# Device-memory rows ordered by partition, and the final gating's work split anew between ScalarE, POOL and VectorE

## What was changed

The two scratch tensors in device memory are addressed as `(p t)` instead of `(t p)`: row `16 p + t` holds tile `t`'s partition `p`. The constant `ids`, from which the indices of gather and scatter are computed, follows. The order of the output is as before. Of the final step, quarter 0's PSUM bank is copied by ScalarE into part of `pT`, and POOL multiplies and adds that quarter; quarter 1 is multiplied and added on VectorE.

```diff
@@ -151,6 +151,7 @@
         load_f = sb("load_f", [P, SLOTS // P, 2])
         idx_f = sb("idx_f", [CAP, NE, 6])
         idx_t = sb("idx_t", [CAP, 3, NE])
+        s2_copy = pT[:, 0:QW].rearrange("p (a b) -> p a b", a=QT)
         idx_load = sb("idx_load", [P, SLOTS // P], U32)
         idx_store = sb("idx_store", [CAP, NE], U32)
         gprob = sb("gprob", [CAP, NE])
@@ -350,7 +351,7 @@
             sp.dma_start(w2[:, :, :, :], L1_ffn_w2.rearrange("e (f p) d -> p e f d", p=P)).then_inc(moe_in, 16)
 
             sp.wait_ge(zeros_ready, 1)
-            sp.dma_start(rows_g.rearrange("(t p) d -> p t d", p=P), bc(zeros[:, :].unsqueeze(1), [P, NT, D])).then_inc(zeros_stored, 16)
+            sp.dma_start(rows_g.rearrange("(p t) d -> p t d", p=P), bc(zeros[:, :].unsqueeze(1), [P, NT, D])).then_inc(zeros_stored, 16)
             filled(sp, "comp")
             sp.dma_start(hT_room[:, :].rearrange("p (t d) -> p t d", d=D), bc(zeros[:, :].unsqueeze(1), [P, NT, D])).then_inc(v0_cleared, 16)
             sp.wait_ge(xns_ready, NQ)
@@ -361,23 +362,23 @@
                 filled(sp, f"A{t}")
             sp.dma_start(w1[:, :, :], L1_ffn_w1.rearrange("e d f -> d e f")).then_inc(moe_in, 16)
 
-            rows = rows_xn2.rearrange("(t p) w -> p t w", p=P)
+            rows = rows_xn2.rearrange("(p t) w -> p t w", p=P)
             for q in range(NQ):
                 ts = slice(QT * q, QT * q + QT)
                 sp.wait_ge(xn2_ready[q], 1)
                 sp.dma_start(rows[:, ts, :], xn2[:, ts, :]).then_inc(rows_stored, 16)
 
             sp.wait_ge(g_stored, 16 * NE)
-            growv = rows_g.rearrange("(t p) d -> p t d", p=P)
+            growv = rows_g.rearrange("(p t) d -> p t d", p=P)
             for q in range(NQ):
                 sp.dma_start(g_tok[:, QT * q:QT * q + QT, :], growv[:, QT * q:QT * q + QT, :]).then_inc(g_in[q], 16)
             outr = out_rows.rearrange("(t p) d -> p t d", p=P)
             at = 0
             for n, tiles in enumerate([QT] * (NQ - 1) + [QT // 2] * 2):
-                if n < 2:
-                    sp.wait_ge(fin_pool, n + 1)
+                if n == 0:
+                    sp.wait_ge(fin_pool, 1)
                 else:
-                    sp.wait_ge(fin_ready, n - 1)
+                    sp.wait_ge(fin_ready, n)
                 sp.dma_start(outr[:, at:at + tiles, :], x[:, at:at + tiles, :]).then_inc(out_stored, 16)
                 at += tiles
             sp.wait_ge(rows_stored, 16 * NQ)
@@ -464,10 +465,11 @@
                                             eo[:, e, :], None, bounds_check=N - 1, oob_is_err=False).then_inc(g_stored, 16)
             moved(pool, "gd1")
             pool.tensor_tensor(gns[:, 1, 6:7], gns[:, 1, 5:6], neghalf[:, 0:1], ALU.pow).then_inc(gn_rstd, 1)
-            for q in range(2):
-                moved(pool, f"s2_{q}")
-                ts = quarter(q)
-                pool.tensor_tensor(x[:, ts, :], x[:, ts, :], g_tok[:, ts, :], ALU.add).then_inc(fin_pool, 1)
+            moved(pool, "s2_0")
+            pool.wait_ge(g_in[0], 16)
+            ts = quarter(0)
+            link(pool.tensor_tensor(g_tok[:, ts, :], s2_copy[:, :, :], g_tok[:, ts, :], ALU.mult))
+            pool.tensor_tensor(x[:, ts, :], x[:, ts, :], g_tok[:, ts, :], ALU.add).then_inc(fin_pool, 1)
 
         @block.scalar
         def _(act):
@@ -698,6 +700,8 @@
             hidden_gelu(7)
             expert_silu(2)
             expert_silu(3)
+            filled(act, "s2_0")
+            act.activation(s2_copy[:, :, :], psum("s2_0")[:, :].rearrange("p (a b) -> p a b", a=QT), ACT.Copy).then_inc(bank_emptied[turn["s2_0"][0]], 1)
             act.wait_ge(norm_ready, 2)
             act.activation(yT[:, QW * 3:QW * 3 + QW], psum("y3")[:, :], ACT.Identity, bias=gns[:, 1, 11:12], scale=gns[:, 1, 7:8])\
                 .then_inc(yn3_ready, 1)
@@ -1519,9 +1523,8 @@
                 dve.wait_ge(g_in[q], 16)
                 dve.tensor_tensor(g_tok[:, ts, :], psum(name)[:, P * i0:P * i0 + P * n].rearrange("p (a b) -> p a b", a=n),
                                   g_tok[:, ts, :], ALU.mult).then_inc(bank_emptied[turn[name][0]], 1)
-                if q >= 2:
-                    moved(dve, name)
-                    dve.tensor_tensor(x[:, ts, :], x[:, ts, :], g_tok[:, ts, :], ALU.add).then_inc(fin_ready, 1)
+                moved(dve, name)
+                dve.tensor_tensor(x[:, ts, :], x[:, ts, :], g_tok[:, ts, :], ALU.add).then_inc(fin_ready, 1)
 
             for c in range(3):
                 chunk_product(0, c)
@@ -1582,7 +1585,7 @@
             norm_middle(1)
             norm_variance(1)
             norm_end(1)
-            for q in range(NQ - 1):
+            for q in range(1, NQ - 1):
                 finish(q)
             for half in range(2):
                 finish(NQ - 1, half)
@@ -1612,8 +1615,8 @@
     c["rev"][:] = np.arange(NE, 0, -1)
     c["slot0"][:] = CAP * np.arange(NE) - 1
     c["iota"][:] = np.arange(SLOTS)
-    c["ids"][:, 0::2] = p[:, None]
-    c["ids"][:, 1::2] = P * np.arange(NT)
+    c["ids"][:, 0::2] = NT * p[:, None]
+    c["ids"][:, 1::2] = np.arange(NT)
     c["oob"][:] = NOWHERE + p[:, None] * NE + np.arange(NE)
     c["reset"][:] = np.arange(NE * NT) % NT != 0
     return np.concatenate([c[k] for k in CONST_COLS], axis=1).astype(np.float32)
```

## The program it belongs to

```python
xn = _layernorm(x)
s = _L0_attn_ref(xn);  g = _silu(_L0_ffn_ref(xn, ...))
x = x + s * g
xn = _layernorm(x)
# retention: masked q k^T with decay, times v, one group norm per batch and head, then W_o
yn = (y - y.mean((1, 3))) / sqrt(y.var((1, 3)) + EPS)
s = (yn.reshape(b, t, dm) * gn_weight + gn_bias) @ W_o.T
# feed-forward: each token goes to one of 8 experts, at most 80 tokens to each; dropped tokens get 0
g = _silu(einsum('nec,ecd->nd', combine_weights, expert_out))
return x + s * g
```

## Baseline

| | before |
|---|---|
| median of 3 runs (lowest to highest) | 198.09 us (197.47 to 198.28) |
| profiled execution, its own time | 197.35 us |
| profiled execution, span of the trace | 195.5 us |
| mean granted TensorE clock | 0.976 |
| busy: TensorE, VectorE, ScalarE, POOL | 166.2, 148.9, 103.4, 44.0 us |
| eight scatters into `rows_g`, all landed | 183.07 us into the span |
| end of VectorE's last addition | 192.94 us into the span |

### Profiler output for the unedited kernel

The page is one execution under the profiler, slowest core; times in us unless marked ns, Lnnn a source line. Parts: engine busy times, 40 slices in busy tenths (PEclk is TensorE's granted clock), DMA queues, the critical chain, the costliest instruction groups (busy, mean ns, idle before and its releaser), DMA issues.

```text
span 195.5 us, 5814 instructions
## 1 busy us (share of the span) xinstructions
PE 166.2 (85%) x2416; PEld 131.8 (67%) x2416; DVE 148.9 (76%) x440; ACT 103.4 (53%) x220; POOL 44.0 (23%) x58
## 2 busy tenths in 40 slices
PE   0158898969999999999589895999999999999740
PEld 0135737933988644899378594886697999999630
DVE  2699689989979999999998889982547436775274
ACT  2143673165614886652758996860894887230010
POOL 1548350000000040213681000000171000446150
PEclk9999999999999999999999998799969999999997
DMA  5923993000033000070496000000021000001347
GB/s 120 282 49 96 267 304 96 0 0 0 5 109 105 0 0 5 1 213 0 142 315 192 3 3 0 3 3 3 3 52 27 3 3 3 10 22 29 96 140 214
DMA packets 20634, 14.27 MB, mean 73 GB/s; under 512 B 2752, under 2 KB 18144, under 8 KB 20608
## 3 DMA queue, kind: packets, MB, share of 16 engines
q1 hardware_dynamic: 19680, 13.19, 23.1%
q0 software_dynamic: 416, 0.66, 1.3%
q10 hardware_dynamic: 512, 0.05, 0.2%
HBM read 8.33 MB, written 3.47 MB: 60 GB/s over the span
## 4 chain that ended last, share of the span: by engine, by line
PE 40%; DVE 36%; ACT 10%; DMA 6%; issue 4%; POOL 1%; SPq 1%; DVEq 0%; ACTq 0%; POOLq 0%
PE bank L893 7%; PE bank L915 4%; DVE stats L1116 4%; PE bank L981 4%; PE bank L775 4%; PE bank L973 4%; PE bank L759 3%; DVE xn L1125 3%; DMA picked_room<-rows_g 3%; PE bank L913 2%; DMA x<-in_L_attn_x 2%; PE bank L933 2%; DVE s L1310 2%; ACT hT_room L629 2%; DVE y L1264 2%
## 5 line engine op out<-in xcount | busy, mean ns | idle before, releaser
L759 PE MATMUL bank<-pT,xnT 128*128 128x512 f32 x64 | 30.3, 619 | 1.9 <-ACT ebuf L503 1.2
L775 PEld LDWEIGHTS bank<-w,ebuf 128*128 128x128 f32 x256 | 29.1, 191 | 1.9 <-issue 1.9
L775 PE MATMUL bank<-w,ebuf 128*128 128x129 f32 x256 | 29.4, 275 | 0.8 <-issue 0.8
L503 ACT ACTIVATE ebuf<-bank 128x512 f32<-128x512 f32 x32 | 18.5, 596 | 9.2 <-PE bank L759 9.2
L759 PEld LDWEIGHTS bank<-pT,xnT 128*128 128x128 f32 x64 | 11.3, 193 | 16.8 <-issue 9.8
L402 POOL TENSOR_SCALAR veps<-mv 128x4 f32<-128x4 f32 (+1 forms) x10 | 3.1, 312 | 67.8 <-DVE mv L1119 58.9
L716 PE MATMUL bank<-cst,xn 128*128 128x128 f32 x36 | 7.1, 331 | 12.4 <-DVE xn L1125 10.6
L716 PEld LDWEIGHTS bank<-cst,xn 128*128 128x128 f32 x36 | 4.8, 166 | 15.4 <-issue 10.0
L539 ACT ACTIVATE s<-bank 128x129 f32<-128x129 f32 x16 | 4.4, 276 | 18.4 <-PE bank L775 18.4
L453 POOL DMA_INDIRECT s<-rows_xn,idx_load x5 | 5.0, 999 | 38.9 <-DVE idx_load L1437 37.7
L403 POOL TENSOR_TENSOR rstd<-veps,neghalf 128x4 f32<-128x4 f32 (+1 forms) x10 | 11.6, 1164 | 0.8
(11 more groups left out here) (239 smaller groups left out, 402.7 us busy)
## 6 DMA issues: line engine op xcount, KB each, us to landing
w<-in_L_ffn_w SPq DMA_DIRECT2D x1, 2048.0 KB, 9.3
x<-in_L_attn_x SPq DMA_DIRECT2D x4, 256.0 KB, 4.9
rows_g<-zeros SPq DMA_DIRECT2D x1, 1024.0 KB, 12.4
hT_room<-zeros SPq DMA_DIRECT2D x1, 1024.0 KB, 5.5
xn<-zeros SPq DMA_DIRECT2D x1, 1024.0 KB, 5.5
rows_xn<-xn SPq DMA_DIRECT2D x4, 256.0 KB, 5.3
picked_room<-rows_g SPq DMA_DIRECT2D x4, 256.0 KB, 4.5
cst<-in_consts SPq DMA_DIRECT2D x1, 772.5 KB, 6.8
```

What stands on the lines that cost most here:

```text
L503: act.activation(ebuf[:, half % 2, j, :], psum(f"S{b}.{h}.{j}")[:, :], ACT.Exp).then_inc(bank_emptied[turn[f"S{b}.{h}.{j}"][0]], 1)
L759: done(pe.matmul(ob[:, :], xnT[:, keys], pT[:, queries], start=True, stop=True), f"S{b}.{h}.{j}")
L775: ins = pe.matmul(ob[:, 0:D + 1], ebuf[:, half % 2, j, P * i:P * i + P], xns[:, TB * b + j, :], start=(j == 0), stop=(j == TB - 1))
```

## Timing with the edit

The edit cost 1.9% of the run time.

| | before | after |
|---|---|---|
| median of 4 runs each (lowest to highest) | 198.19 us (197.47 to 200.14) | 201.05 us (199.28 to 202.22) |
| ratio | | 1.0187, 95% interval 1.013 to 1.0243 |
| profiled execution, its own time | 197.35 us | 200.22 us |
| span of the trace | 195.5 us | 198.3 us |
| last quarter's statistics (`y3`) begin | 183.49 us | 184.51 us |

The kernel became slower, by about 1%. A later repetition alone gave the smaller ratio 1.0042 (0.9985 to 1.01). With it and all runs of the kernel before, the changed kernel's median is 200.18 us (16 runs) against 198.21 (38 runs): 2.0 us, or 1.0%.

The account below looks back on a forecast made before the run. The prediction saw the end bound by two chains meeting on VectorE, second normalization and scattered-row loads. A best sum of -1.0 us, mostly given back by a 0.6 to 1.2 us charge, gave 198.0 us, range 197.0 to 199.2.

Parts of the forecast that it names:

- the charge of 0.6 to 1.2 us for the hold: Before the last normalization: POOL's new multiply slows VectorE's scale, shift and normalization, giving back most of the gain, 0.6 to 1.2 us.
- its strongest way to end slower: At the last normalization: held through both POOL operations, 2.5 us, so the end comes 1.5 us later, 199.6 us.
- the likely case: At the kernel's end: 0.6 to 1.2 us charged against a best sum of -1.0 us; 198.0 us, no measurable change.
- The gain of 1.0 us: Kernel's end, best sum: loads about 0.2 us, multiply less -0.75, addition more about +0.7, undisturbed addition about 0.8.
- One multiply less, one addition more: VectorE's final work: loses one multiply (-0.75 us) and gains one addition (about +0.7 us).
- an addition no longer slowed: VectorE's final work: the full-size addition of 1.52 us, if it no longer meets POOL, saves about 0.8 us.
- the stall of 1.89 us in the third load's issue: SyncE's loads of scattered rows: longer runs per partition bring the third issue to the others' 0.4 to 0.5 us.
- all four loads in before VectorE asks: Loads before the final work: all four in before VectorE asks, worth about 0.2 us as the third quarter came only just late.
- the first quarter loaded when POOL's power ends: Before the last normalization: quarter 0 is loaded and copied by then, so POOL's multiply can start at 186.65 us.

## Review

### Why the prediction was wrong

The prediction was 198.0 us (197.0 to 199.2), no measurable change; measured were 201.05 us in the first runs and 200.18 over all. **The main cause: POOL's new multiply starts in the same instant as VectorE's two small normalization operations and, with the addition behind it, holds both.** They take 1.23 and 1.30 us where 0.16 and 0.22 were needed, and quarter 2 is normalized 6.32 us after the last statistics begin, not 4.16: 2.16 us. From those statistics to the end it is 13.8 us, not 12.0; those 1.8 us are nearly all of the 2.0 us between the medians over all runs. With nothing changed but POOL's multiply put behind the normalization, the two operations took 0.16 and 0.22 us again and quarter 2 was normalized after 4.17 us.

**The step that failed: the charge of 0.6 to 1.2 us for the hold, which measured 2.16.** The prediction foresaw the collision and where it starts, behind the power that POOL takes for the normalization. It also had the pattern: early in the kernel four VectorE operations took 3.40 us beside three POOL multiplies of about 1 us, and 1.08 us alone, so that VectorE gets through about one operation for each of POOL's. By that pattern two small operations cost both POOL operations, 2.5 us. The forecast kept this for its strongest way to end slower, 199.6 us, which already lay outside its own range, and charged at most half of it in the likely case, with no row for a milder case. The changed kernel's two traces show the full hold, 2.16 and 2.15 us. With the same numbers computed by operations with one tensor operand the two took 0.21 and 0.27 us beside the same POOL multiply, so that the second tensor is what they waited for there. The Trainium skill, "SBUF — State Buffer", section "Who interferes with whom", says that a VectorE instruction with two SBUF inputs contends with a GpSimd instruction that reads SBUF, and that whichever issues first blocks the other. The traces agree that they contend: POOL's multiply led by 0.04 us, and VectorE's operation ended 0.02 us after it. On who blocks whom they agree for this first pair only: VectorE's second operation is recorded 0.02 to 0.03 us ahead of POOL's addition in all three traces with this collision, and was held all the same.

**A term was missing: TensorE's clock.** The hold left TensorE idle for 4.16 us, its granted clock went from 1.00 to 0.50, and the last two projections took 3.78 us in place of 2.05. With three otherwise unused products filling that time, the clock stayed at 1.00 and the final work took 4.25 us in place of 5.17: 0.9 us. The Trainium skill, "TensorE: Matmul & The Clock Gate", section "What's actually happening", puts it that activity releases a throttle that is otherwise on; these two traces agree.

**The gain of 1.0 us and the hold are not separate terms, as the forecast had them.** One multiply less, one addition more and an addition no longer slowed make the final work (from quarter 2's scale and shift to VectorE's last addition) 5.29 - 4.25 = 1.04 us shorter with the clock kept, the size that was forecast; with the clock lost, 0.12 us is left. VectorE's addition of quarter 2 fell from 1.52 to 0.69 us as forecast. But in both cases POOL had finished its two operations before the final work began, because they ran during the hold. With POOL's multiply put behind the normalization, VectorE's two full-size additions took 1.07 and 1.03 us beside POOL, and the final work took 5.25 us.

**The loads.** The forecast had the new row order end the stall of 1.89 us in the third load's issue. In the changed kernel the stall is gone, and the four issues took 1.75 us, not 3.40. But the order is not shown to be the reason: with the row order alone that issue still took 1.59 us, with the split alone 1.32 us, and the stall is absent only from the five traces with both halves of the change. In the three traces with the stall, a packet of the queue that the profile lists as `q8 instruction` starts within 0.1 us of the third issue; in the other five that packet starts 0.3 us or more after the last issue has ended. No run tests whether that is the cause, so that this step came true by luck as far as is known. The forecast also had all four loads in before VectorE asks. In the changed kernel VectorE asked 3.2 us later than before; with POOL held back, it still waited 0.2 us for the first quarter it needed. With the row order alone changed the median was 198.26 us against 198.23 (ratio 0.9967 to 1.011), so no gain or cost of the order is seen.

The forecast had the first quarter loaded when POOL's power ends, and the collision hangs on that: in the changed kernel it landed 0.7 us earlier than that. Neither half of the change brought this about alone. With the old order and the new split POOL waited 0.41 us for the quarter, the small operations ran free, and the stretch to the end was 12.5 us. With the order alone the quarter landed 0.3 us or more after the power's end.

**Not settled:** TensorE pauses once just ahead of the last quarter's products. The pause was 0.6 us in the kernel before and with either half of the change alone, and 0.9 to 1.3 us in the five traces with both halves. In step with it POOL's power ended 3.5 us after the first load's issue in those three traces and 3.8 to 4.2 us after it in the five, so the pause may be what let the first quarter be in time. Nothing in the profile says what ends the pause, and no run was made for it. The other differences ahead of the statistics, such as the granted clock between 100 and 170 us, 0.91 to 1.00 by stretch, go both ways between runs and halves of the change.

### What to carry to other kernels

Before work goes to POOL, look up what VectorE does in that very stretch: POOL's multiplies and additions of two tensors hold VectorE's two-tensor operations until the POOL instruction ends, however small they are, so a column of one number per partition can cost 1.2 us. If such a column operation lies on the chain, write it with per-partition scalars in place of a second tensor; here that took the two operations from 2.5 to 0.5 us. It does not free a large operation: the scale and shift of 128x512 has one tensor and was held too. Moving POOL's work later helps only if nothing on VectorE meets it there. And an earlier transfer is not free of effect: ask which waiting engine it releases, and into what.

### What the runs showed of the hardware

What a held operation loses goes with what is left of POOL's instruction and not with its own length. A column of one number per partition lost 1.07 us (1.23 us for 0.16) with 1.21 us of POOL's 128x512 multiply left. VectorE's scale and shift of 128x512 lost 0.92 us (1.47 us for 0.55) with 1.19 us left and 0.39 us with 0.64 us left. POOL is held too: its addition took 1.59 us in place of 1.26 when it started during an addition of VectorE's.

Not every POOL instruction that reads SBUF holds VectorE, which is narrower than the rule cited above: in the kernel before, POOL's addition of one number per partition to 128x1024 numbers (2.86 us) ran across four VectorE operations with two SBUF tensors of 128x128, which took 1.14 us together, as with POOL idle. An operation of VectorE with a PSUM operand was not held: with the new split and the old row order the multiply of quarter 1 took 0.68 us beside POOL's addition.

TensorE's clock after a short idle time is no constant: after 2.0 us of it, it stayed at 1.00 in the kernel before and with POOL's multiply put later, and was 0.50 with the row order alone.
